# Graph attention layer: 256-number table rows, per-edge row scores, bands of 16 target columns, and a multiply in two partition halves

**Trace summary.** How to read it: one execution, slowest core, us unless ns; L and a number is a source line. 1 busy time by engine, 2 the same in 40 slices (tenths; PEclk the granted TensorE clock), 3 DMA queues, 4 the chain that set the end, 5 groups by cost and what they waited for, 6 DMA issues and landing times.

```text
span 2154.5 us, 23536 instructions
## 1 busy us (share of the span) xinstructions
PE 1303.8 (61%) x4344; PEld 755.7 (35%) x4344; DVE 1319.7 (61%) x5552; ACT 270.8 (13%) x784; POOL 1552.7 (72%) x1637
## 2 busy tenths in 40 slices
PE   0036665666666666666666666666566665666666
PEld 0023333333333333333333333333333333333333
DVE  8357656565665656656566565665656556565665
ACT  2201111111111111111111111111111111111111
POOL 4077777777777777777777777777777777777773
PEclk8567777767777777777777777777776777767787
DMA  3365555555555555555555555555555555555553
GB/s 131 124 204 152 172 158 177 159 170 171 158 177 157 172 167 162 176 158 172 163 166 175 158 172 159 170 174 161 172 158 171 171 162 172 157 172 167 167 168 84
DMA packets 133502, 351.99 MB, mean 163 GB/s; under 512 B 49221, under 2 KB 62490, under 8 KB 132732
## 3 DMA queue, kind: packets, MB, share of 16 engines
q0 software_dynamic: 77376, 217.99, 36.1%
q1 hardware_dynamic: 41566, 114.88, 15.5%
q10 hardware_dynamic: 14540, 18.90, 2.5%
HBM read 338.65 MB, written 13.00 MB: 163 GB/s over the span
## 4 chain that ended last, share of the span: by engine, by line
POOL 41%; issue 20%; PE 18%; DVE 8%; DMA 6%; ACT 1%; DVEq 0%; POOLq 0%; ACTq 0%
POOL rows L714 41%; PE t_node L634 16%; DMA rows<-row_table,src_idx 6%; DVE masked L565 2%; DVE attr L542 2%; DVE masked L595 1%; ACT weights L653 1%; PE t_maxB L627 1%; DVE max_diag L580 1%; DVE beside L592 1%; DVE chunk_max L576 0%; DVE score_sum L551 0%; DVE beside L553 0%; PE t_out L508 0%; DVE attr_dot L542 0%
## 5 line engine op out<-in xcount | busy, mean ns | idle before, releaser
L714 POOL DMA_INDIRECT rows<-row_table,src_idx x1612 | 1527.7, 948 | 573.6 <-issue 567.8
L634 PE MATMUL t_node<-rows,weights 128*64 128x257 f32 x3224 | 1020.8, 491 | 212.9 <-ACT weights L653 212.9
L634 PEld LDWEIGHTS t_node<-rows,weights 128*64 128x64 f32 x3224 | 562.5, 180 | 634.0 <-issue 266.5
L551 DVE TENSOR_TENSOR score_sum<-attr_dot,rows 128x12 f32<-128x12 f32 x135 | 24.2, 179 | 611.1 <-DMA rows<-row_table,src_idx 611.1
L542 DVE CUSTOM_DVE_ANT_0 attr<-attr,beside 128x128 f32<-128x128 f32 x1612 | 363.0, 279 | 0.0
L620 PE MATMUL t_maxT<-ident,tile_max 128*128 128x128 f32 x135 | 52.5, 389 | 440.5 <-DVE tile_max L570 431.8
L653 ACT ACTIVATE weights<-masked 128x384 f32<-128x384 f32 x270 | 132.9, 521 | 859.6 <-DVE masked L595 859.6
L570 DVE TENSOR_REDUCE tile_max<-masked 128x64 f32<-128x768 f32 x135 | 193.3, 1432 | 4.7
L620 PEld LDWEIGHTS t_maxT<-ident,tile_max 128*128 128x128 f32 x135 | 21.1, 157 | 498.6 <-DVE tile_max L570 489.0
L664 ACT COPY node_sums<-t_node 64x256 f32<-64x256 f32 x135 | 49.4, 366 | 933.2 <-PE t_node L634 933.2
L595 DVE TENSOR_TENSOR masked<-masked,beside 128x384 f32<-128x384 f32 x270 | 137.1, 548 | 4.7
(11 more groups left out here) (71 smaller groups left out, 554.1 us busy)
## 6 DMA issues: line engine op xcount, KB each, us to landing
attr<-in_edge_attr SPq DMA_DIRECT2D x134, 768.0 KB, 4.6
rows<-row_table,src_idx POOLq DMA_INDIRECT x1612, 2.8
x_here<-in_x ACTq DMA_DIRECT2D x48, 128.0 KB, 4.1
out<-gained ACTq DMA_DIRECT2D x45, 128.0 KB, 2.8
row_table<-t_rows ACTq DMA_DIRECT2D x3, 1031.2 KB
x_rows<-in_x SPq DMA_DIRECT2D x3, 1000.0 KB
row_table<-t_rows ACTq DMA_DIRECT2D x3, 902.3 KB
x_rows<-in_x SPq DMA_DIRECT2D x3, 875.0 KB
```

What stands on the lines that cost most here:

```text
L634: mm = pe.matmul(t_node[0:WINDOW, :], weights[:, s, j, :], rows[:, s, j, 0:D + 1], start=(j == t), stop=(j == TILES - 1))
L714: pool.indirect_dma_start(rows[:, s, j, :], None, table, bass.IndirectOffsetOnAxis(ap=src_idx[:, s, j:j + 1], axis=0)).then_inc(rows_in[s] ...
```

**Timings so far.**

| What | Value |
|---|---|
| Median of the runs | 2154.89 us |
| Span of the profiled execution | 2154.5 us |
| GpSimd busy | 1552.7 us (72%) |
| VectorE busy | 1319.7 us (61%) |
| TensorE matmul busy | 1303.8 us (61%) |
| ScalarE busy | 270.8 us (13%) |
| First gather begins | 108.62 us |
| Compare of a chunk, 128x768 (line 558) | mean 948 ns |
| Mask of a chunk, 128x768 (line 565) | mean 951 ns |
| Maximum over tiles (line 570) | mean 1432 ns |
| Shift of half a chunk, 128x384 (line 595) | mean 548 ns |
| Edge dot product of a tile (line 542) | mean 279 ns |
| Multiply t_node (line 634), 3224 matmuls | 1020.8 us |
| Queue of the gathers | 217.99 MB, 36.1% of 16 DMA engines |

**Computes.**

```python
h = jnp.maximum(_layernorm(x), 0.0)
hw = h @ Wn.T + bn
e = edge_attr @ We.T + be
a = leaky_relu(sum((hw[src] + e) * attn, axis=-1), 0.01)
m = segment_max(a, dst)
a = exp(a - m[dst])
a = a / (segment_sum(a, dst)[dst] + 1e-16)
out = x + relu(segment_sum(hw[src] * a[:, None], dst))
```

**Modification.**

- The table rows hold the 256 features only. The node's share of the score is no longer worked out once for each node and gathered with the row; VectorE works it out for each edge tile from the gathered row and the vector `u_bc`, by one instruction per tile, started from the edge dot product. The one beside each row is written once into the row buffers in SBUF.
- Edges lie in tiles in sorted order (edge j*128+p in tile j instead of p*12+j), so a tile spans few targets. Each tile has a band of 16 of the 64 target columns, and bands of neighbouring tiles are 4 columns apart. Compare, mask, shift and exponential work on 12x16 columns instead of 12x64; the maximum over tiles is taken over overlapping bands, up to 4 per column. The exponential writes the band into a 64-column weight tile whose other columns are zero.
- The loads of edge features read 512-byte pieces (128 numbers) instead of 6 KB pieces.
- Even tiles are multiplied into PSUM partitions 0 to 63 and odd tiles into 64 to 127; the two halves are added when the sums are turned, by a matmul with two stacked identities.
- The shift and the exponential are one instruction per chunk each, instead of two.
- Counting the edges outside their window takes three more passes over all 1620 columns, once.

```diff
-    table = nc.dram_tensor("row_table", [N, ROW], F32, kind="Internal").ap()
+    table = nc.dram_tensor("row_table", [N, D], F32, kind="Internal").ap()
...
-            def node_scores(dve, q):
...
-                node_scores(dve, q)
...
-            nc.vector.tensor_tensor(score_sum[:, t:], attr_dot[:, t:], rows[:, s, t:, SCORE], ALU.add).then_inc(summed, 1)
-            dve.wait_ge(summed, c + 1)
+            for i, j in enumerate(range(t, TILES)):
+                if i >= SPARE or has(c, 1):
+                    dve.wait_ge(dotted, c * TILES + max(0, i - SPARE + 1))
+                nc.vector.tensor_tensor_reduce(spent[:, i % SPARE, :], rows[:, s, j, 0:D], u_bc[:], 1.0,
+                                               attr_dot[:, j:j + 1], ALU.mult, ALU.add, score_sum[:, j:j + 1]
+                                               ).then_inc(dotted, 1)
...
-            nc.vector.tensor_tensor(masked[:, t:, :], per_node(node_iota, t), per_tile(dst_here, t),
+            nc.vector.tensor_tensor(in_band[:, t:, :], band[:, t:, :], per_tile(dst_here, t, BAND),
                                     ALU.not_equal).then_inc(differs, 1)
...
-            nc.vector.tensor_reduce(tile_max[:, 0:WINDOW], masked[:, t:, :].rearrange("p j n -> p n j"),
+            nc.vector.tensor_reduce(tile_max[:, 0:STEP * (TILES + EDGE)].rearrange("p (q b) -> p q b", b=STEP),
+                                    per_step, AX.X, ALU.max).then_inc(tile_max_ready, 1)
...
-            for part in halves(t):
-                nc.vector.tensor_tensor(masked[:, part, :], masked[:, part, :],
-                                        per_node(new_max, part.start, part.stop), ALU.subtract).then_inc(shifted, 1)
+                nc.vector.tensor_tensor(in_band[:, t:, :], in_band[:, t:, :],
+                                        strided(new_max, STEP * t, [STEP, TILES - t], [1, BAND]),
+                                        ALU.subtract).then_inc(shifted, 1)
...
-            for half, part in enumerate(halves(t)):
-                pe.wait_ge(weights_ready, 2 * c + half + 1)
-                for j in range(part.start, part.stop):
-                    mm = pe.matmul(t_node[0:WINDOW, :], weights[:, s, j, :], rows[:, s, j, 0:D + 1],
-                                   start=(j == t), stop=(j == TILES - 1))
+            pe.wait_ge(weights_ready, c + 1)
+            for j in range(t, TILES):
+                half = (j % 2) * WINDOW
+                mm = pe.matmul(t_node[half:half + WINDOW, :], weights[:, s, j, :], rows[:, s, j, 0:D + 1],
+                               start=(j - t < 2), stop=(j >= TILES - 2))
...
-                mm = pe.transpose(t_sums[:, h, :], node_sums[:, h * P:(h + 1) * P], ident[:])
+                mm = pe.matmul(t_sums[:, h, :], node_sums[:, h * P:(h + 1) * P], both_halves[:], start=True, stop=True)
...
-                nc.scalar.activation(weights[:, s, part, :], masked[:, part, :], ACT.Exp).then_inc(weights_ready, 1)
+                here = strided(weights[:, s, t:, :], STEP * t, [WINDOW + STEP, TILES - t], [1, BAND])
+                nc.scalar.activation(here, in_band[:, t:, :], ACT.Exp).then_inc(weights_ready, 1)
...
-                    sp.dma_start(attr[:, s, t:, :], edges.rearrange("(p j) k -> p j k", p=P)).then_inc(attr_in[s], 16)
+                    sp.dma_start(attr[:, s, t:, :], edges.rearrange("(j p) k -> p j k", p=P)).then_inc(attr_in[s], 16)
...
-                        pool.indirect_dma_start(rows[:, s, j, :], None, table,
+                        pool.indirect_dma_start(rows[:, s, j, 0:D], None, table,
...
+                nc.vector.memset(banded[:], MASKED).then_inc(blanked, 1)
+                nc.vector.memset(weights[:], 0.0).then_inc(zeroed, 1)
+                nc.vector.memset(rows[:, :, :, ONE:ONE + 1], 1.0).then_inc(zeroed, 1)
```

More of the change, by code:

```diff
@@ L34 @@
 WINDOW = 64
+STEP = 4
+BAND = 16
+SPARE = 3
+BEFORE = 16
+AHEAD = 53
+NOWHERE = -1000
 CHUNK = TILES * P
@@ L90, in gnn_layer @@
     ROW = D + ROW_PAD
-    ONE, SCORE = D, D + 1
+    ONE = D
     NCH = chunks_of(E)
@@ L122, in gnn_layer @@
         iota_sb = sb("iota_sb", [P, WINDOW])
-        wn_sb = sb("wn_sb", [P, H, D])
+        band_sb = sb("band_sb", [P, TILES, BAND])
+        both_halves = sb("both_halves", [P, WINDOW])
         finish_w = sb("finish_w", [P, H + 1, D + 1])
@@ L139, in gnn_layer @@
         tile_max = sb("tile_max", [P, P])
+        loc_left = sb("loc_left", [P, TILES])
         node_sums = sb("node_sums", [P, (H + 1) * P])
@@ L156, in gnn_layer @@
         t_node = ps("t_node", [P, D + 1])
-        t_sums = ps("t_sums", [P, H + 1, P])
+        t_sums = ps("t_sums", [P, H + 1, WINDOW])
         t_out = [ps(f"t_out{s}", [P, 512]) for s in range(SLOTS)]
@@ L166, in gnn_layer, with strided @@
         score = beside[:, DE + 2 * WINDOW:DE + 2 * WINDOW + TILES]
+        at = DE + 2 * WINDOW + TILES
+        band = beside[:, at:at + TILES * BAND].rearrange("p (j k) -> p j k", k=BAND)
+        def strided(ap, start, *dims):
+            return bass.AP(ap.tensor, ap.offset + start, [list(ap.ap[0]), *[list(d) for d in dims]])
         t_setup = [t_out[0], t_out[1]]
@@ L213, in gnn_layer @@
         shifted = sem("shifted")
+        blanked = sem("blanked")
+        zeroed = sem("zeroed")
         decay_ready = sem("decay_ready")
@@ L231, in stand, with per_tile @@
             eng.sem_inc(passed, 1)
-        def per_tile(ap, t):
-            return ap.unsqueeze(2).to_broadcast([P, TILES - t, WINDOW])
+        def per_tile(ap, t, width=WINDOW):
+            return ap.unsqueeze(2).to_broadcast([P, TILES - t, width])
         def per_node(ap, t, end=TILES):
@@ L277, in gnn_layer @@
         with ExitStack() as st:
+            wn_sb = st.enter_context(nc.sbuf_tensor("wn_sb", [P, H, D], F32))
+            attn_wide = st.enter_context(nc.sbuf_tensor("attn_wide", [P, H, P], F32))
             x_rows = st.enter_context(nc.sbuf_tensor("x_rows", [TP, N // TP, D], F32))
-            t_rows = [st.enter_context(nc.sbuf_tensor(f"t_rows{s}", [TP, GROUP_ROWS, ROW], F32)) for s in range(SLOTS)]
+            t_rows = [st.enter_context(nc.sbuf_tensor(f"t_rows{s}", [TP, GROUP_ROWS, D], F32)) for s in range(SLOTS)]
             stats = slots(st, "stats", [P, GROUP_ROWS, 6])
@@ L316, in _ @@
                 nc.gpsimd.memset(node_sums[:], 0.0)
-                nc.gpsimd.memset(tile_max[:], 0.0)
-                for s in range(SLOTS):
-                    nc.gpsimd.memset(t_rows[s][:, :, D:ROW], 0.0)
+                nc.gpsimd.memset(tile_max[:], MASKED)
                 plain = (LAST - 1) * SLOTS
-                nc.gpsimd.iota(finished_below[:, 0:plain], pattern=[[P, LAST - 1], [0, SLOTS]], base=0,
+                nc.gpsimd.iota(finished_below[:, 0:plain], pattern=[[P, LAST - 1], [0, SLOTS]], base=BEFORE,
                                channel_multiplier=0, allow_small_or_imprecise_dtypes=True)
                 for turn, blocks in finish_in.items():
-                    nc.gpsimd.memset(finished_below[:, turn * SLOTS:(turn + 1) * SLOTS], float((blocks[-1][0] + 1) * P))
+                    nc.gpsimd.memset(finished_below[:, turn * SLOTS:(turn + 1) * SLOTS], float((blocks[-1][0] + 1) * P + BEFORE))
                 nc.gpsimd.iota(iota_sb[:], pattern=[[1, WINDOW]], base=0, channel_multiplier=0,
+                               allow_small_or_imprecise_dtypes=True)
+                nc.gpsimd.iota(band_sb[:], pattern=[[STEP, TILES], [1, BAND]], base=0, channel_multiplier=0,
                                allow_small_or_imprecise_dtypes=True)
@@ L334, in _ @@
                                         compare_op=ALU.not_equal, fill=1.0,
[L335 to L338, removed]
+                                        base=0, pattern=[[0, 1]], channel_multiplier=1).then_inc(consts_ready, 1)
                 nc.gpsimd.memset(node_max[:], NO_MAX)
@@ L403, in _ @@
                 dve.wait_ge(weights_in, 3 * 16)
+                nc.vector.tensor_tensor(both_halves[:], ident[:, 0:WINDOW], ident[:, WINDOW:P], ALU.add)
                 for h in range(H):
@@ L412, in _ @@
                 nc.vector.tensor_copy(node_iota, iota_sb[:])
+                nc.vector.tensor_copy(band, band_sb[:])
                 nc.vector.tensor_copy(v_bc, t_setup[0][:, D:D + DE])
@@ L471, in gnn_layer @@
         attr_dot = chunk_sb("attr_dot", [P, TILES])
+        spent = chunk_sb("spent", [P, SPARE, D])
         score_sum = chunk_sb("score_sum", [P, TILES])
         masked = chunk_sb("masked", [P, TILES, WINDOW])
+        EDGE = BAND // STEP - 1
+        banded = chunk_sb("banded", [P, TILES + 2 * EDGE, BAND])
+        in_band = banded[:, EDGE:EDGE + TILES, :]
+        per_step = strided(banded[:], EDGE * STEP, [BAND, TILES + EDGE], [1, STEP], [BAND - STEP, EDGE + 1])
         weights = chunk_sb("weights", [P, SLOTS, TILES, WINDOW])
@@ L550, in add_scores @@
             dve.wait_ge(attr_used, c + 1)
-            nc.vector.tensor_tensor(score_sum[:, t:], attr_dot[:, t:], rows[:, s, t:, SCORE], ALU.add).then_inc(summed, 1)
```

(81 more changed lines are left out.)

44 lines of the change are left out of this document (21 added, 23 removed).

**Effect.** Run time stayed within half a per cent, up by 0.3%.

The changed kernel takes 2161.82 us (median of 8 runs, 2160.87 to 2162.71), the kernel before 2154.9 us (8 runs): 0.3% slower, ratio 1.003 with a 95% interval of [1.002, 1.004]. The range of the prediction, 2165 to 2330 us, lies above it. The spans of the two profiled executions differ by 5.0 us (2154.5 and 2159.5 us). The runs of one kernel scatter by 1.8 us (8 runs of after) to 5.1 us (9 runs of one of the experiments), so sums taken from two traces may be off by about 2 us (an estimate).

A forecast was written before the change was run, and what follows sets the result against it. The prediction took GpSimd's gathers to bound the kernel: gather waits add 119 us (0.9 us per chunk), three more passes about 3 us, the smaller table gives back some 2 us; it forecast 2275 us, range 2165 to 2330 us.

The forecast's parts named there:

- the gathers bound the kernel: Whole loop: 1612 GpSimd gathers, 0.95 us each and 0.30 us apart, set the time; work removed from VectorE and TensorE gives almost nothing.
- a smaller row leaves the gather at 0.95 us: Gathers in the loop: rows shrink from 1056 to 1024 bytes, 3%, but each gather still handles 128 rows and stays 0.95 us.
- a gather waits for a running dot product with two SBUF operands: New dot product per gathered tile: a gather begun under it ends 0.82 us behind it, as seen with the 1620-column passes.
- each of the three or four gathers that begin during a chunk's twelve dot products waits 0 to 0.4 us: Dot products in each chunk: they cover 4.9 us; waits cost 0.9 us per chunk, 119 us over about 132 chunks.
- no other instruction of the loop comes to lengthen gathers: Rest of the loop: most frequent VectorE operations avoid holding up gathers by a PSUM operand; no time was charged for others.
- The small terms: Outside the gather waits: storing the smaller table before the loop gives back some 2 us; three more 1620-column passes cost about 3 us.
- The start: Before the loop: storing the smaller table gives back some 2 us.
- Three more passes over 1620 columns: VectorE passes that run once: they cost about 3 us.
- The work behind the last gather: End of the kernel, after the last gather: the prediction had no term for it.
- The strongest way to the other side: Loop: gathers slip through between consecutive dot products, nothing else lengthens them, only the smaller table is seen, 2152 us; chance of faster 0.12.

**Why the prediction was wrong.**

The main cause of the measured outcome, 6.9 us more in the medians, is that more gathers on GpSimd begin under a VectorE instruction with two SBUF operands and wait for it: 5 gathers were lengthened before, 76 after, and the sum of all rose from 1527.7 to 1534.6 us. The multiply of the sums by the decay, which the change only moved, makes up 4.8 us of this, the new dot products 1.4 us, one-time passes 0.5 us. (That both differences are 6.9 us is by chance: in the traces an earlier start, 3.9 us, and longer work behind the last gather, 2.0 us, stand beside it.) With both kinds of instruction that do this in the loop given one PSUM operand, the kernel took 2155.11 us instead of 2161.82 us, the time of the kernel before (ratio 1.0003, interval [0.9993, 1.0012]).

- **That the gathers bound the kernel: right.** VectorE's busy time rose from 1319.7 to 1683.5 us and the matmuls' fell from 1303.8 to 1048.5 us, and neither is seen in the time. The gathers stay 0.30 us apart from the first to the last. The bands and the two partition halves shortened what was not on the path.
- **That a smaller row leaves the gather at 0.95 us: right.** Undisturbed gathers take 945.5 ns with rows of 1056 bytes and 945.7 ns with 1024.
- **That a gather waits for a running dot product with two SBUF operands: right.** With the dot products moved by 0.12 us against the gathers (by one more VectorE instruction ahead of them), 113 gathers waited for them, 8.1 us in all, and the kernel took 2168.66 us; with the same instruction and the vector `u_bc` in PSUM none of 256 gathers in the same position waited, and it took 2159.72 us. The Trainium skill, "SBUF — State Buffer", section "SBUF: two separate sides", says that a VectorE instruction with two SBUF inputs and a GpSimd one that reads SBUF exclude each other, and that the first to start holds the port pair for its whole instruction. The trace agrees where VectorE began well ahead: a waiting gather ends 0.82 us behind the end of the instruction. It does not agree the other way round: the 783 dot products that begin 0.1 to 0.8 us into a gather take 0.48 us (0.486 at most). Nor does it where both begin together: a gather that begins up to 0.06 us behind a dot product's start is not held up, and the dot product takes some 0.51 us (the longest of all 0.53).
- **That each of the three or four gathers that begin during a chunk's twelve dot products waits 0 to 0.4 us, 0.9 us per chunk, 119 us in all: wrong, and this is the step that failed.** Measured in the changed kernel: 17 gathers and 1.4 us, 0.01 us per chunk. Two errors made it up. First, the prediction let the gather behind a freed one fall "just behind" the third next start and counted that as a wait. But that is the place that costs nothing: gathers come 1.25 us apart and dot products 0.406 us, three of which are 1.22 us, so each gather begins about 0.03 us later in its dot product than the one before; once it begins in the first 0.06 us of one it is not held up, and the dot product takes some 0.03 us longer, which keeps the next gather in the same place. Of 398 gathers that began in the first 0.06 us of a dot product, none was lengthened. Second, the first gather of a series has a place of its own, set by when the rows land: in 71 of 134 series 0.30 to 0.41 us into a dot product of 0.48 us, so that little or nothing is left to wait for 0.125 us later, and in 49 in the first 0.06 us; only 14 lie in between. That it is a matter of place and not of principle is what the moved dot products show.
- **That no other instruction of the loop comes to lengthen gathers (the sum has no term for it): wrong by 4.8 us.** The multiply of the sums by the decay, 0.36 us per chunk, is the same instruction in both kernels and always had two SBUF operands. Before, no gather began under it; the change moved it, and it lengthens 53. With its decay copied to PSUM alone, the kernel took 2157.75 us. This is the largest part of the loss, and no line of the diff names it. So the direction that was forecast, slower, came out for the greater part by an instruction that the prediction did not look at.
- **The small terms.** The start gained 3.9 us, not 2. Three more passes over 1620 columns cost 0.4 us, not 3: two of them have a PSUM operand, and the gathers under them took 0.95 us. The work behind the last gather, which the prediction left out, grew by 2.0 us, 1.0 of it the last turning of the sums.
- **The strongest way to the other side**, gathers slipping through between dot products, was given 2152 us; the kernel that has it in the loop (both operands in PSUM) took 2155.11 us.

What stays open: why the medians differ by 6.9 us and the traces by 5.0. The profiled execution of the kernel before has a span (2154.5 us) just above those of its 24 later runs (2149.9 to 2154.4 us). Their median span is 2152.8 us, against 2159.5 us of the changed kernel's 8 runs, so by median spans the two are 6.7 us apart; the time outside the span is a median of 1.8 us before and about 2.35 us after. No run was made on where these 1.7 us and 0.5 us come from.

**What to carry to other kernels.**

Where GpSimd issues gathers back to back, look in the trace at which VectorE instruction is already running when each gather starts, and give the instruction found there one PSUM operand; a longer instruction with a PSUM operand costs less there (a pass of 1.84 us: the gather stayed at 0.95 us) than a short one with two in SBUF (a multiply of 0.36 us: 1.04 us). A contention that hits only at certain moments is priced by where the starts fall, not by the share of time that such instructions run: a periodic chain can lock to the other and cost nothing (398 starts, none lengthened), and an untouched instruction that moves can cost more than the new ones. So before charging every meeting the mean wait, lay two periods against each other for a few rounds, and include what the loser does next.

**What was not expected of the hardware.**

- A gather and a dot product that start together cost each other little: the gather stays at 0.95 us, the dot product goes from 0.48 to some 0.51 us (0.53 at most).
- Starting the edge dot product from a value in SBUF instead of the constant 0.0 (the same 128 columns, the same PSUM operand) goes with 339 ns in place of 279, 60 ns for each of 1612; no run changed that alone.
- The multiply of a chunk took 4.4 to 5.4 us in two partition halves, against 6.9 to 8.3 us in one (24 matmuls each, nine chunks around 1000 us), although the mean granted clock of the loop (105 to 2110 us), which changes between 1.2 and 2.4 GHz, was lower, 0.65 against 0.74 of full speed, while the matmuls' busy time in it fell from 1272 to 1017 us.
- Edge features loaded in pieces of 512 bytes instead of 6 KB made 230622 packets of 41566 in that queue, but took 18.9% of the DMA engines' time instead of 15.5%, and land in 5.3 us instead of 4.6 (median).
